# Key and value folds from fp16 halves, the value folds between the first attention bodies

**Profile.** One profiled execution on the slowest core, in us unless ns is written; L12 is line 12 of the kernel. 1 busy time (PEld: TensorE's weight loads), 2 busy tenths in 40 slices (PEclk: granted clock), 3 DMA queues, 4 the chain that ended last, 5 costly groups with the idle time before them and its releaser, 6 DMA issues. The chain is left out here.

```text
span 548.5 us, 12556 instructions
## 1 busy us (share of the span) xinstructions
PE 486.7 (89%) x2889; PEld 320.8 (58%) x2890; DVE 281.7 (51%) x933; ACT 301.0 (55%) x947; POOL 264.8 (48%) x276
## 2 busy tenths in 40 slices
PE   8998799999989998307999999999999999999981
PEld 4665587777777776203655556566565555655550
DVE  0481589989999998852333333333333333333330
ACT  3455899989989989202434444444444444444430
POOL 7000237888888888760243443434343434334342
PEclk9799999999999999857999999999999999999997
DMA  8910034354354452243889988879899887888872
GB/s 243 356 57 1 11 134 140 122 180 164 113 184 139 145 172 95 90 163 67 129 117 152 131 138 125 136 123 134 134 151 137 127 131 133 124 135 138 133 110 26
DMA packets 158909, 71.85 MB, mean 131 GB/s; under 512 B 127852, under 2 KB 152097, under 8 KB 158881
## 3 DMA queue, kind: packets, MB, share of 16 engines
q1 hardware_dynamic: 134785, 52.66, 42.7%
q0 software_dynamic: 13296, 18.23, 19.2%
q10 hardware_dynamic: 10800, 0.63, 1.6%
HBM read 18.93 MB, written 24.63 MB: 79 GB/s over the span
## 5 line engine op out<-in xcount | busy, mean ns | idle before, releaser
L932 PE MATMUL ps<-w_hi,a_hi 128*128 x568 | 185.9, 327 | 23.7 <-DMA a_hi<-expert_rows 18.4
L504 POOL DMA_INDIRECT out<-x,note x71 | 110.9, 1562 | 187.5 <-DMA out<-x,note 80.5
L933 PE MATMUL ps<-w_lo,a_hi 128*128 x568 | 185.8, 327 | 0.0
L934 PE MATMUL ps<-w_hi,a_hi 128*128 x568 | 185.7, 327 | 0.0
L851 DVE SCALAR_TENSOR_TENSOR stage<-ps,stage 128x512 f32<-128x512 f32 x71 | 49.1, 691 | 141.1 <-PE ps L934 133.0
L614 ACT ACTIVATE stage<-stage 128x512 f16<-128x512 f32 x71 | 44.7, 630 | 99.2 <-DVE stage L851 99.2
L932 PEld LDWEIGHTS ps<-w_hi,a_hi 128*128 128x128 f16 x568 | 55.7, 98 | 65.5 <-issue 30.6
L943 PE MATMUL ps<-b_all,pT 128*128 128x264 f32 (+1 forms) x320 | 79.0, 394 | 13.2 <-DVE logit L766 11.5
L565 ACT ACTIVATE prob<-ps,bias 128x77 f32<-128x77 f32 x256 | 79.6, 357 | 11.4 <-DVE bias L788 11.2
L611 ACT ACTIVATE stage<-ps 128x512 f32<-128x512 f32 x71 | 42.4, 597 | 76.8 <-PE ps L934 70.1
L934 PEld LDWEIGHTS ps<-w_hi,a_hi 128*128 128x128 f16 x568 | 55.7, 98 | 37.0 <-issue 0.8
(11 more groups left out here) (166 smaller groups left out, 577.1 us busy)
## 6 DMA issues: line engine op xcount, KB each, us to landing
stage<-in_L_ffn_w_kernel SPq DMA_DIRECT2D x16, 512.0 KB, 3.8
x<-in_x SPq DMA_DIRECT2D x4, 1024.0 KB, 9.9
stage<-in_L_ffn_wo_kernel SPq DMA_DIRECT2D x8, 512.0 KB, 3.3
out<-x SPq DMA_DIRECT2D x32, 128.0 KB
expert_rows<-pad SPq DMA_DIRECT2D x11, 136.0 KB, 6.7
a_hi<-expert_rows SPq DMA_TRANSPOSE x71, 3.8
note<-expert_rows ACTq DMA_DIRECT2D x71, 1.0 KB, 2.8
a_hi<-stage SPq DMA_TRANSPOSE x71
```

What stands on the lines that cost most here:

```text
L504: nc.gpsimd.indirect_dma_start(out[:, :], bass.IndirectOffsetOnAxis(ap=note_u[:, sl, 1:2], axis=0), yo[:, sl, :], None, compute_op=ALU.add ...
L932: mm(dst, hi, w_hi_, start=first, stop=False)
L933: mm(dst, hi, w_lo_, start=False, stop=False)
L934: return mm(dst, lo, w_hi_, start=False, stop=final)
```

**Old kernel.**

- time, median of 3 runs: 551.62 us (551.36 to 558.05)
- profiled execution, its own time: 550.26 us
- span of that execution: 548.5 us
- TensorE matmuls busy: 486.7 us (89%)
- ScalarE busy: 301.0 us (55%)
- VectorE busy: 281.7 us (51%)
- GpSimd busy: 264.8 us (48%)
- mean granted clock: 0.962

**Computes.**

```python
x = x + attention(layernorm(x), ctx_768, Wq, Wk, Wv, Wo, bo)   # x (4,1024,256), ctx (4,77,192), 8 heads of 64
x = x + experts(layernorm(x), gate, w0, w1, wo)                # silu(x w0) * (x w1), top 2 of 8

def attention(x, context, Wq, Wk, Wv, Wo, bo):
    q, k, v = x @ Wq, context @ Wk, context @ Wv               # split into heads
    attn = softmax(q k^T * 64 ** -0.5)
    return (attn v) @ Wo + bo
```

**Change tried.** The halves of the keys, of Wq, of the values and of Wo are made once in fp16 (high on ScalarE with a scale, low on VectorE), and every fold is three fp16 products (high x high, high x low, low x high) in the place of one fp32 product. The keys are folded before the gate's bias job (woG), and before the statistics of more than the first 8 tiles. The bias is one product of its own (bo); the first chunk of each value fold (HEADS) gets it added by VectorE. The value folds, the other statistics and the second part of the layer norm's chain stand behind single bodies of `attend`, through PSUM banks 5 to 7. The order of the loads is as before.

```diff
+    SQ = 64.0
+    SK = 16.0
...
+        kT_hi, kT_lo = (early("hi", [P, NP, NB * L], half=True) for n in range(2))
+        wo_hi, wo_lo = (early("hi", [P, NP, DX], half=True) for n in range(2))
+        bo_head = early("hi", [P, DX])
+        wqT_hi, wqT_lo = (early("lo", [P, NP, D], half=True) for n in range(2))
...
         jobs = [("ctxT", 0, 0), ("ctxT", 1, 0)]
         jobs += [("kT", m, 0) for m in range(NP)]
         jobs += [("wqT", m, 0) for m in range(NP * D // 512)]
+        PLAIN = len(jobs)
         jobs += [("vT", m, 0) for m in range(NP)]
         jobs += [("woT", k, 0) for k in range(KD)]
-        jobs += [("mean", 0, 0), ("woG", 0, 0)]
-        COPIES = len(jobs)
+        jobs += [("mean", 0, 0)]
+        KEYS_AT = len(jobs)
         jobs += [("A", h, k) for h in range(H) for k in range(KD)]
-        FOLDED = len(jobs)
-        jobs += [("B", b, c) for b in range(NB) for c in range(KL)]
-        LN1_AT = len(jobs) - 3
+        KEYS = len(jobs)
+        jobs += [("woG", 0, 0), ("bo", 0, 0)]
+        B_AT = len(jobs)
+        jobs += [("B", b, 0) for b in range(NB)]
+        jobs += [("B", b, c) for b in range(NB) for c in range(1, KL)]
+        def batch(b):
+            return range(B_AT + NB + b * (KL - 1), B_AT + NB + (b + 1) * (KL - 1))
+        HEADS = range(B_AT, B_AT + NB)
+        bank_of = [n % 8 if n < KEYS else BP + (n - KEYS) % 3 for n in range(len(jobs))]
+        by_act = [what != "mean" and (what, c) != ("B", 0) for what, m, c in jobs]
+        by_dve = [what in ("kT", "wqT", "A", "mean", "vT", "woG") or (what, c) == ("B", 0) for what, m, c in jobs]
+        def copied(n):
+            return sum(by_act[:n + 1])
+        def lowered(n):
+            return sum(by_dve[:n + 1])
         TX = NT // 4
+        LN1_FIRST, LN1_REST = slice(0, TX), slice(TX, NT)
...
+                    return nc.scalar.activation(wqT_hi[:, 2 * m:2 * m + 2, :].rearrange("p a d -> p (a d)"), bank[:, :], ACT.Copy, scale=SQ)
+                if what == "kT":
+                    return nc.scalar.activation(kT_hi[:, m, :], bank[:, 0:NB * L], ACT.Copy, scale=SK)
+                if what == "vT":
+                    nc.scalar.activation(vT_hi[0:DH, m, :, P:P + L], by_batch[0:DH], ACT.Copy, scale=SK)
+                    return nc.scalar.activation(vT_hi[DH:P, m, :, P + L:P + PAIR], by_batch[DH:P], ACT.Copy, scale=SK)
...
+                if what == "woG":
+                    nc.scalar.activation(bo[:, D:DX], bank[0:1, NP * E:(NP + 1) * E], ACT.Copy)
+                    return nc.scalar.activation(wo_hi[:, :, D:DX], bank[:, 0:NP * E].rearrange("p (m e) -> p m e", m=NP), ACT.Copy, scale=SQ)
+                if what == "bo":
+                    return nc.scalar.activation(bo_head[:, :], bank[:, 0:DX], ACT.Copy)
+                return nc.scalar.activation(b_all[:, m, k, :], bank[:, 0:DX], ACT.Copy, scale=1.0 / (SQ * SK))
+            def ln1_root(g, ts):
+                act.wait_ge(s["ln1_ve"], g + 1)
+                nc.scalar.activation(tmp2[:, ts], tmp1[:, ts], ACT.Ln).then_inc(s["ln1_act"], 1)
+                act.wait_ge(s["ln1_act"], g + 1)
+                nc.scalar.activation(rstd1[:, ts], tmp2[:, ts], ACT.Exp, scale=-0.5).then_inc(s["ln1_r0"], 1)
+            take(range(PLAIN))
+            act.wait_ge(s["vT_zeroed"], 1)
+            take(range(PLAIN, KEYS_AT))
+            act.wait_ge(s["small_loaded"], 48)
+            nc.scalar.activation(a_hi[:, :, :, HL:HLX], gate[:, :, :].unsqueeze(1).to_broadcast([P, NB, KD, E]),
+                                 ACT.Copy, scale=SA).then_inc(s["gate_hi"], 1)
+            act.wait_ge(s["wo_loaded"], 16)
+            nc.scalar.activation(wo_hi[:, :, 0:D], wo[:, :, :], ACT.Copy, scale=SQ).then_inc(s["wo_hi_ready"], 1)
+            ln1_root(0, LN1_FIRST)
+            take(range(KEYS_AT, KEYS))
             act.wait_ge(s["ln1_ready"], 1)
+            taking = {-3: range(KEYS, B_AT), -2: batch(0), -1: batch(1), 0: batch(2)}
...
+                body(i, q, live, pair, part)
+                if isinstance(i, int) and i in taking:
+                    take(taking[i])
+                if isinstance(i, int) and i == 2:
+                    ln1_root(1, LN1_REST)
...
+            def lower_one(what, m, k, bank):
...
+                if what == "kT":
+                    return v.scalar_tensor_tensor(kT_lo[:, m, :], bank[:, 0:NB * L], SK, kT_hi[:, m, :], ALU.mult, ALU.subtract)
+                if what == "wqT":
+                    hi, lo = (half[:, 2 * m:2 * m + 2, :].rearrange("p a d -> p (a d)") for half in (wqT_hi, wqT_lo))
+                    return v.scalar_tensor_tensor(lo, bank[:, :], SQ, hi, ALU.mult, ALU.subtract)
...
+                return v.scalar_tensor_tensor(b_all[:, m, k, :], bank[:, 0:DX], 1.0 / (SQ * SK), bo_head[:, :], ALU.mult, ALU.add)
...
+            lower(range(PLAIN))
+            for n in range(NP):
+                lower([PLAIN + n])
+                stats(range(TX // NP * n, TX // NP * (n + 1)))
+            lower(range(PLAIN + NP, KEYS_AT))
+            ln1_variance(0, LN1_FIRST)
+            dve.wait_ge(s["gate_hi"], 1)
             v.scalar_tensor_tensor(a_lo[:, :, :, HL:HLX], gate[:, :, :].unsqueeze(1).to_broadcast([P, NB, KD, E]), SA, a_hi[:, :, :, HL:HLX],
                                    ALU.mult, ALU.subtract).then_inc(s["gate_lo"], 1)
-            for n in range(COPIES, FOLDED):
-                low(n)
-                stats(AHEAD + n - COPIES)
-            for t in range(AHEAD + FOLDED - COPIES, NT):
-                stats(t)
...
+            ln1_rest(0, LN1_FIRST)
+            lower(range(KEYS_AT, KEYS))
+            dve.wait_ge(s["wo_hi_ready"], 1)
+            v.scalar_tensor_tensor(wo_lo[:, :, 0:D], wo[:, :, :], SQ, wo_hi[:, :, 0:D], ALU.mult, ALU.subtract).then_inc(s["wo_lo_ready"], 1)
+            lower([KEYS])
+            stats(range(TX, TX + 4))
...
+                if isinstance(i, int) and i == 1:
+                    dve.wait_ge(s["setup_done_pe"], len(jobs))
...
+                if isinstance(i, int) and i == -2:
+                    lower(HEADS)
+                    stats(range(TX + 4, 2 * TX))
+                if isinstance(i, int) and i == -1:
+                    stats(range(2 * TX, 3 * TX - 2))
+                if isinstance(i, int) and i == 0:
+                    stats(range(3 * TX - 2, 3 * TX + 4))
+                if isinstance(i, int) and i == 1:
+                    stats(range(3 * TX + 4, NT))
+                    ln1_variance(1, LN1_REST)
+                if isinstance(i, int) and i == 3:
+                    ln1_rest(1, LN1_REST)
...
+            reads = {"kT": ["ctxT"], "A": ["kT", "wqT"], "woG": ["woT", "mean"], "bo": ["woG"], "B": ["vT", "woG"]}
...
+                elif what == "bo":
+                    last = mm(bank[:, 0:DX], head0[:, :], bo[:, :], start=True, stop=True)
                 elif what == "A":
-                    lo = m % 2 * DH
-                    last = mm(bank[:, 0:NB * L], wqT[lo:lo + DH, m // 2, k * P:(k + 1) * P], kT[lo:lo + DH, m // 2, :], start=True, stop=True)
+                    rows_h, cols = slice(m % 2 * DH, m % 2 * DH + DH), slice(k * P, (k + 1) * P)
+                    last = split_product(bank[:, 0:NB * L], wqT_hi[rows_h, m // 2, cols], wqT_lo[rows_h, m // 2, cols],
+                                         kT_hi[rows_h, m // 2, :], kT_lo[rows_h, m // 2, :], True, True)
                 else:
                     pairs = [p for p in range(NP) if p * PAIR < min((k + 1) * P, HL) and (p + 1) * PAIR > k * P]
-                    if k == 0:
-                        mm(bank[:, 0:DX], head0[:, :], bo[:, :], start=True, stop=False)
                     for p in pairs:
                         c0 = P + k * P - p * PAIR
-                        last = mm(bank[:, 0:DX], vT[:, p, m, c0:c0 + P], wo[:, p, :], start=(p == pairs[0] and k > 0), stop=(p == pairs[-1]))
-                last.then_inc(s["setup_done_pe"], 1)
-                made[what] = n + 1
-            pe.wait_ge(s["setup_lo"], FOLDED - COPIES)
-            pe.wait_ge(s["setup_hi"], len(jobs) - COPIES)
+                        last = split_product(bank[:, 0:DX], vT_hi[:, p, m, c0:c0 + P], vT_lo[:, p, m, c0:c0 + P],
+                                             wo_hi[:, p, :], wo_lo[:, p, :], p == pairs[0], p == pairs[-1])
+                return last
+            make(range(B_AT))
+            gone(KEYS - 1)
             pe.wait_ge(s["gate_lo"], 1)
+            making = {-3: [*HEADS, *batch(0)], -1: batch(1), 0: [*batch(2), *batch(3)]}
...
+                if isinstance(i, int) and i in making:
+                    make(making[i])
+                    if i == 0:
+                        for n in range(len(jobs) - 3, len(jobs)):
+                            gone(n)
+            attend(pe, attend_body)
```

More of the change, by code:

```diff
@@ L140, in xattn_moe, with early @@
         taken = {"hi": 0, "lo": 0}
-        def early(where, shape):
-            area = {"hi": w_hi, "lo": w_lo}[where][:, :, :].rearrange("p a n -> p (a n)").bitcast(f32)
```

(147 more changed lines are left out.)

58 lines of the change are left out of this document (4 added, 54 removed).

**After the run.** Faster: a run takes 0.99% less time than it did.

The changed kernel takes 545.16 us (median of 6 runs; before 551.25 in 6 runs of the same session). The ratio is 0.9901, its 95% interval 0.9873 to 0.9929: 1.0% faster, some 5.5 us, where 542 us was predicted. Disturbed runs, more than 1.5% above the fastest of the same kernel, are in these medians but are left out of every ratio. The profiled execution took 545.34 us, its span is 543.6 us against 548.5.

The account below looks back on a forecast made before the run. Serial setup on TensorE ahead of the first attention tile was taken as the bound. An earlier start (-16 us) plus value folds paid (6) gave -10, with 0.5 given back for the second statistics chain: about 542 us, range 536.5 to 548.

Parts of the forecast that it names:

- within 2% of the kernel before: Whole kernel: time within 2% of before, chance 0.59; faster by over 2% had 0.38, slower by over 2% 0.03.
- The start of the attention: Serial setup before the first attention tile: keys done near 31 us, first transposes near 34.5 us, 16 us earlier than before.
- 5 us of the value folds hidden and 6 paid: Value folds between attention bodies -3 and 0: 96 fp16 products, 10.7 us, of which 5 us hidden and 6 paid.
- the statistics in VectorE's gaps: VectorE during attention: the 24 remaining row statistics mostly fit its gaps, as it was busy 2.79 of 4 us.
- room on TensorE: Attention fill at 58 to 62 us: TensorE busy only 1.32 of 4 us, so value folds have room there.
- the wait behind such copies for batch 1: ScalarE in the first attention bodies: exponentials wait behind its copies of batch 1; no separate size given.
- 0.5 for the chain: Second chain of statistics: 0.5 us of the gain given back.
- The way to slower: Clock stays 0.50 through keys and values: 9.7 us more, fill hides 5 at best, some 556 us; slower by over 2%: 0.03.

**Why the prediction was right in its direction and too hopeful in its sum.**

**Outcome and cause.** The change makes the kernel 1.0% faster (551.25 to 545.16 us, ratio 0.9901), because the attention begins 15.5 us earlier, and not by more because 9.6 us of these are given back in the first five tiles, most of them to the moved value folds and their copies on ScalarE. A tile is followed here by the reciprocal of its softmax sum, which VectorE makes after the tile's last exponential; a step is the time between those of two tiles, and the lead how much earlier it comes than in the kernel before. Predicted was 542 us, that is 9.5 us gained; 5.5 (by the ratio) to 6 us (by the medians) are gained. The measured time lies inside the predicted range of 536.5 to 548 us, and within 2% of the kernel before, as was held most likely; that does not make the sum right, as over 3 us of its gain are missing. Of the 6.0 us of lead at the last tile, 4.5 come from moving the value folds between the attention bodies: with them put back ahead of it, 1.5 were left.

**The start of the attention: right in time, in part for another reason.** The prediction had the keys done near 31 us, for products at half clock and a wait for the first row statistics, and the first transposes of x near 34.5. VectorE ended its 16 low halves of the key folds at 31.08 us, the transposes came at 34.95. VectorE set that pace: it began the halves at 24.82 us, after the first group's statistics, and made one every 0.39 us without a gap. TensorE had waited for it 2.2 us and ended its last key product at 29.3 us, so that its half clock in this stretch (granted 0.50 from 26 to 28 us) cost nothing. The low halves had no price in the prediction; that they ended near the forecast 31 us is luck. With the value folds put back ahead of the attention, still as fp16 products, the transposes came at 48.11 us, against 50.48 in the kernel before: only 2.4 of the 15.5 us are due to narrower products and the new order, the rest is the folds' new place.

**The failed step: 5 us of the value folds hidden and 6 paid, and the statistics in VectorE's gaps.** This is where the sum went wrong: 6 us were booked for the value folds and 0.5 for the statistics, and 9.6 were paid in all, some 7.8 and 1.8. The traces and runs split them:

- 4.5 us ahead of the first scores. The first chunks of all batches and the folds of batch 0, 33 products, stand there: starts 0.22 us apart until 39 us, at a granted clock of 0.50, and 0.11 after that. By these distances the half clock cost 1.8 of the 4.5 us (an estimate: 17 starts at 0.22 instead of 0.11).
- 0.7 us more up to the sum of tile 0's exponentials. It is the difference of two things: the exponentials' bias was ready at 44.0 us, but they began at 46.13, behind the copies of batch 1 on ScalarE (2.1 us); and the first scores ran at full clock instead of half (12 products in 1.6 us, 2.9 in the kernel before), which gave back 1.4.
- 3.1 us between tiles 0 and 1. The prediction looked for room on TensorE, which was busy 1.32 of 4 us in the old fill. But ScalarE was busy 3.82 of these same 4 us (58 to 62 us of the kernel before), and each fold has a copy on ScalarE. The prediction named the wait behind such copies for batch 1 only. Eight of them (batches 2 and 3) stand in its order between the exponentials of tile 0 and of tile 1. With the eight copies left out and TensorE's 42 products kept, the step from tile 0 to tile 1 fell from 7.31 to 4.68 us; with the products out as well it was 4.67, and with the second group of statistics out too 4.23, as in the kernel before. So 2.6 of the 3.1 us are the copies', the rest is VectorE's statistics, and the products are free as long as no copy waits for them. Where copies do, their length counts: with fp32 products and the same eight copies the step took 8.25 us.
- 1.35 us for the second group of row statistics (0.5 between tiles 1 and 2, 0.9 between tiles 3 and 4). The prediction booked 0.5 for the chain and took the statistics as mostly hidden. With the group left out both steps were gone and the stretch from tile 0 to tile 31 took 161.86 us instead of 163.28. With the copies and products of batches 2 and 3 gone as well, it took 158.87 us (one run), and 158.93 in the kernel before: for the stretch behind tile 0 the account is closed. What stands ahead of it (4.5 and 0.7 us) is read from the traces and was not taken apart by a run.

The costs overlap: from tile 0 to tile 31 the copies alone out saved 2.2 us, the statistics alone 1.4, both together 4.4. While the copies hold up the exponentials, VectorE makes its statistics unseen; with the copies gone, the statistics are what the step waits for.

**The way to slower (half clock through keys and values, some 556 us): came in part, at a smaller price.** In the keys the granted 0.50 was hidden behind VectorE. It fell again at 32 to 34 us, after TensorE had been busy only 1.26 and 1.16 us in the two stretches of 2 us before, while VectorE finished the low halves, and it stayed at 0.50 to 38 us: this is the 1.8 us above. From 40 us on it was 1.00 in the attention's first bodies. The Trainium skill, "TensorE: Matmul & The Clock Gate", section "Wait — 56ns, not 53.3ns?", gives start to start as the columns over 1.2 GHz cold, and over 2.4 GHz and 2.5 ns more when warm; for 264 columns that is an estimate of 220 and 112.5 ns. The trace agrees: 0.22 and 0.11 us. Three fp16 products take 0.34 us at full clock and the fp32 product in whose place they stand 0.48 (3.83 us for a batch's eight), so the narrower type saves 0.14 us per product.

**In-order engines.** What was missed is that the place in an engine's order is a price of its own. The scores of tile 1 were reduced and their bias written by 50.3 us, yet the exponentials began at 53.45. The Trainium skill, in the same page's section "Architectural detail: the array is 16× 32×32, not 1× 128×128", says that TensorE's queue can pull weight loads ahead, while those of ScalarE and VectorE are strictly first in, first out. The trace agrees for ScalarE, with the 3 us that ready exponentials stood behind copies, and for VectorE, where the reciprocal of tile 4 came 1.0 us after its last exponential, behind the chain of the second group (0.2 us in the kernel before).

**What stays open.** 6.0 us of lead at the first expert product become 4.9 in the spans of the two profiled runs and 5.5 in the ratio. The experts' stretch is 298.4 us before and 299.5 after with the same work; its length varied by up to 1.7 us between the four traced kernels that give the experts the same rows, so this difference is not explained, nor is it shown to be the change's. With the value folds as fp32 products in the same places, the time was 545.97 us and the lead at tile 31 was 3.5 us instead of 6.0, so what fp16 brings for the values is 2.5 us in the attention and not shown in the total.

**What to carry to other kernels.**

Work that is moved into the fill of a pipeline must fit there on every engine it touches: take the old fill row by row, and check the copy out of PSUM as well as the product. If one engine is already full in the fill (here ScalarE, 3.82 of 4 us), an operation put in its order ahead of the critical one is mostly paid: eight copies, 2.9 us of ScalarE's time, cost 2.6 us in their step and 2.2 us to the end. A copy also passes on the wait for its product, so the product's length counts behind it. Follow one event per tile through both traces: the lead shows at which tile each microsecond is lost, to 0.1 us, where the ratio of the total times is uncertain by some 1.5 us.

**What the runs showed of the hardware.**

- The granted clock of the same stretch differed between kernels whose first 28 us are nearly alike. Between 28 and 32 us it was 0.77 and 1.00 in the changed kernel, and 0.50 all the way from 28 to 40 us in both kernels without the copies of batches 2 and 3, in one of which the products were out too. The gate's 16 bias products took 3.55 us there instead of 2.19. The first scores came 1.5 us later (42.66 and 42.69 against 41.20 us), as much as an experiment's effect. Whether the edit or chance did it is not shown: the third kernel without these copies, the one that also leaves out the second group of statistics, had the same 0.50, and the kernel that leaves out this group alone did not.
- The pipeline behind the first five tiles repeats to 0.1 us: the lead of the changed kernel was 5.9 to 6.0 us at each of the tiles 4 to 31, over 140 us.
